# The order of work in a recurrent layer beside a mixture of experts: attention rearranged on all engines, squares and residual sum on ScalarE, first expert pair in four loads

**Profile.** How to read it: one execution, slowest core, us unless ns; L and a number is a source line. 1 busy time by engine, 2 the same in 40 slices (tenths; PEclk the granted TensorE clock), 3 DMA queues, 4 the chain that set the end, 5 groups by cost and what they waited for, 6 DMA issues and landing times.

```text
span 133.2 us, 2103 instructions
## 1 busy us (share of the span) xinstructions
PE 118.0 (89%) x614; PEld 76.6 (57%) x614; DVE 73.2 (55%) x260; ACT 64.3 (48%) x117; POOL 72.6 (55%) x85
## 2 busy tenths in 40 slices
PE   2979997999599891986999999999999999999980
PEld 1344646454144340432986987979779777564670
DVE  6689980887908879999441514425144231210382
ACT  4155997774789989964514042240422493000021
POOL 5004778777877878000076478777787777860000
PEclk9999999999999999999999999999999999999999
DMA  3999659781111111125068848568483111114984
GB/s 66 367 291 378 255 208 387 195 284 60 42 62 40 60 40 62 29 70 118 7 144 226 239 96 244 169 173 231 146 261 125 36 52 35 52 35 90 378 321 158
DMA packets 17691, 20.75 MB, mean 156 GB/s; under 512 B 2799, under 2 KB 13298, under 8 KB 17682
## 3 DMA queue, kind: packets, MB, share of 16 engines
q1 hardware_dynamic: 9730, 10.52, 25.6%
q10 hardware_dynamic: 5648, 5.90, 14.2%
q0 software_dynamic: 2304, 4.23, 9.6%
HBM read 10.61 MB, written 10.56 MB: 159 GB/s over the span
## 4 chain that ended last, share of the span: by engine, by line
PE 49%; DMA 13%; DVE 12%; issue 9%; ACT 7%; POOL 5%; POOLq 1%; ACTq 1%; DVEq 0%
PE ps L1064 13%; PE ps L1049 8%; PE ps L946 8%; PE ps L937 6%; POOL choice_rows L396 5%; DMA back<-choice_rows 5%; DVE gate_x L792 4%; PE ps L956 3%; DMA w<-w_d 3%; PE ps L927 3%; DMA x<-x_d 2%; PE ps L1039 2%; PE ps L1084 2%; ACT L445 2%; PE ps L917 2%
## 5 line engine op out<-in xcount | busy, mean ns | idle before, releaser
L396 POOL DMA_INDIRECT choice_rows<-ye,tags x40 | 38.9, 972 | 26.9 <-DVE ye L851 13.1
L387 POOL DMA_INDIRECT slot_rows<-rows,slot x32 | 31.8, 993 | 18.6 <-issue 10.1
L565 ACT ACTIVATE hid<-ps 128x640 f32<-128x640 f32 x14 | 9.8, 703 | 28.5 <-PE ps L1049 28.5
L956 PE MATMUL ps<-ones 128*128 128x512 bf16 x72 | 19.8, 411 | 2.4 <-POOL expert_id L370 2.4
L1064 PE MATMUL ps<-w,hid 128*128 128x128 f32 x168 | 21.3, 278 | 0.3 <-DMA w<-w_d 0.3
L1064 PEld LDWEIGHTS ps<-w,hid 128*128 128x128 f32 x168 | 19.8, 192 | 2.8 <-ACT hid L565 1.5
L1049 PE MATMUL ps<-xe_t,w 128*128 128x320 f32 x56 | 16.4, 437 | 0.0
L946 PE MATMUL ps<-proj,watt 128*128 128x512 f32 x32 | 14.5, 595 | 0.6 <-DVE gate_x L758 0.6
L956 PEld LDWEIGHTS ps<-ones 128*128 128x128 bf16 x72 | 7.4, 107 | 10.0 <-issue 2.5
L1049 PEld LDWEIGHTS ps<-xe_t,w 128*128 128x128 f32 x56 | 10.1, 190 | 3.6 <-DVE xe_t L809 0.2
L819 DVE COPY ye<-ps 128x256 f32<-128x256 f32 (+1 forms) x14 | 6.8, 491 | 9.8 <-PE ps L1064 9.4
(11 more groups left out here) (105 smaller groups left out, 174.3 us busy)
## 6 DMA issues: line engine op xcount, KB each, us to landing
w<-w_d ACTq DMA_DIRECT2D x16, 256.0 KB, 3.5
slot_rows<-empty_rows SPq DMA_DIRECT2D x5, 520.0 KB, 6.7
choice_rows<-zeros SPq DMA_DIRECT2D x1, 2048.0 KB, 9.7
xe<-slot_rows SPq DMA_DIRECT2D x15, 97.5 KB, 2.5
back<-choice_rows SPq DMA_DIRECT2D x4, 256.0 KB, 5.7
back<-choice_rows ACTq DMA_DIRECT2D x4, 256.0 KB, 6.1
xe<-slot_rows SPq DMA_DIRECT2D x15, 65.0 KB, 2.5
x<-x_d SPq DMA_DIRECT2D x3, 256.0 KB, 5.9
```

Source lines behind the costliest of these rows:

```text
L387: pool.indirect_dma_start(slot_rows, bass.IndirectOffsetOnAxis(slot[:, k, j:j + 1], 0), rows[:, j, 0:ROW], None, bounds_check=NSLOT - 1, o ...
L396: pool.indirect_dma_start(choice_rows, bass.IndirectOffsetOnAxis(tags[:, r, n:n + 1], 0), ye[:, r, n, :], None, bounds_check=last_id, oob_ ...
L565: nc.scalar.activation(hid[:, o, :, o * HALF:o * HALF + CAP], ps[:, HID[o]:HID[o] + FB, 0:CAP], ACT.Gelu).then_inc(s_gelu, 1)
L956: mm(bank(b), ones[:], ones[:].unsqueeze(1).to_broadcast([P, 4, P]), start=True, stop=True)
```

**Old kernel.**

| | before |
|---|---|
| time, median of 3 runs (lowest to highest) | 134.69 us (134.22 to 139.18) |
| the profiled execution: time | 135.0 us |
| its span in the trace | 133.2 us |
| TensorE busy | 118.0 us (89%) |
| VectorE busy | 73.2 us (55%) |
| ScalarE busy | 64.3 us (48%) |
| GpSimd busy | 72.6 us (55%) |
| clock granted to TensorE | full in all 40 slices |

**Task.**

```python
xn = layernorm(x)                                   # over the 128 values
# "attention": a two-way gated linear recurrence
xg = gelu(xn)
for d in (fwd, bwd):                                # bwd runs from the end of each sequence
    p = xg @ Wx[d] + bx[d]
    gate_x = sigmoid(p @ Wgx[d] + bgx[d])
    a = sigmoid(p @ Wga[d] + bga[d]) * sigmoid(a_logit[d])
    h[d] = scan(h = a * h_before + sqrt(1 - a * a) * gate_x * p)
    out[d] = h[d] @ Wo[d] + bo[d]
att = gelu((out[fwd] + out[bwd]) / 2 + xn) @ ld_W + ld_b + xn
# 16 experts, each token to its top 2, at most 320 places for each expert
probs = sigmoid(xn @ gate_w.T)
weights = top2(probs) / (sum + 1e-6)
ffn = sum over k of weights[k] * (gelu(xn @ w1[e_k]) @ w2[e_k])   # where a place was free
return x + att + ffn
```

**Modification.** The programs of ScalarE, VectorE and TensorE take the attention's steps in another order. The squares of chunks 0 and 1 go from VectorE to ScalarE, in one instruction for both directions. The sum of `x` and the normalised rows goes from one VectorE instruction to 16 on ScalarE (`base`), each a scale and a bias by token, between the experts. Rows of the fourth load are normalised on VectorE. The input GELU reads the transposed rows from PSUM. Projection of chunk 3 comes after the gates of chunk 2 on ScalarE and on TensorE. VectorE scans one direction of one chunk at a time. The rows of the first expert pair come by four loads in place of seven. Declarations and renamed waits are left out:

```diff
--- before.py
+++ after.py
...
@@ -311,11 +313,9 @@
 
             sp.wait_ge(s_sent, 16 * NT * K)
 
-            for g in range(2 * SHARED):
-                load_parts(0, 0, 0, g, g + 1, s_xe_early[g // 2])
-            load_parts(0, 0, 0, PARTS - 1, PARTS, s_xe_early[SHARED])
-            load_parts(0, 0, 1, 0, PARTS, s_xe_early[SHARED])
-            load_parts(0, 0, 1, 1, PARTS - 1, s_xe_early[SHARED])
+            for o in range(2):
+                for first in range(2):
+                    load_parts(0, 0, o, first, PARTS - first, s_xe_early[o])
             load_rows(0, 1)
             sp.sem_inc(s_tags_free, 2)
             sp.wait_ge(s_tags, 1)
@@ -458,8 +458,8 @@
                 nc.scalar.copy(xn_t[:, start * P:end * P], xnt_bank(i)).then_inc(s_xnt, 1)
 
             def gelu_in(c):
-                act.wait_ge(s_xnt, c + 2)
-                nc.scalar.activation(xg_t[:, chunk(c)], xn_t[:, chunk(c)], ACT.Gelu_apprx_tanh).then_inc(s_xg, 1)
+                act.wait_ge(s_xnt_ps, c + 2)
+                nc.scalar.activation(xg_t[:, chunk(c)], bank(GATE[c]), ACT.Gelu_apprx_tanh).then_inc(s_xg, 1)
 
             def project(c):
                 for d in range(2):
@@ -486,18 +486,17 @@
             normalise(2)
             root(3)
             copy_out(2)
-            normalise(3)
             root(4)
             load_table(ACT.Gelu_apprx_tanh)
             gelu_in(0)
-            copy_out(3)
             gelu_in(1)
-            gelu_in(2)
             act.wait_ge(s_wts, 32)
             project(0)
-            copy_out(4)
+            gelu_in(2)
+            copy_out(3)
             gelu_in(3)
             load_table(ACT.Sigmoid)
+            copy_out(4)
             project(1)
 
             nc.scalar.activation(aexp[:], cols[:, A_LOGIT:A_LOGIT + 2], ACT.Sigmoid).then_inc(s_aexp, 1)
@@ -505,21 +504,20 @@
             load_w1(0, 1)
             load_w2(0, 0)
 
-            def gates(c):
-                for d in range(2):
-                    for n, (dst, b) in enumerate(((bank(GATE[2 * d]), B_GX), (decay[:, d, chunk(c)], B_GA))):
-                        act.wait_ge(s_gate_ps, 4 * c + 2 * d + n + 1)
-                        nc.scalar.activation(dst, bank(GATE[2 * d + n]), ACT.Sigmoid,
-                                             bias=cols[:, b + d:b + d + 1]).then_inc(s_gate, 1)
+            def gates(c, d):
+                for n, (dst, b) in enumerate(((bank(GATE[2 * d]), B_GX), (decay[:, d, chunk(c)], B_GA))):
+                    act.wait_ge(s_gate_ps, 4 * c + 2 * d + n + 1)
+                    nc.scalar.activation(dst, bank(GATE[2 * d + n]), ACT.Sigmoid,
+                                         bias=cols[:, b + d:b + d + 1]).then_inc(s_gate, 1)
 
             def square(c):
 
                 act.wait_ge(s_a, 2 * c + 2)
-                nc.scalar.activation(norm[:, :, chunk(c)], decay[:, :, chunk(c)], ACT.Square).then_inc(s_sq, 2)
+                nc.scalar.activation(norm[:, :, chunk(c)], decay[:, :, chunk(c)], ACT.Square).then_inc(s_sq, 1)
 
             def norms(c):
 
-                act.wait_ge(s_sq, 2 * c + 2)
+                act.wait_ge(s_sq, c + 1)
                 if c == 0:
                     act.wait_ge(s_slot, len(GROUPS))
                 elif c == 2:
@@ -530,20 +528,29 @@
                     nc.scalar.activation(to, norm[:, ds, chunk(c)], ACT.Sqrt,
                                          scale=-1.0, bias=consts[:, 1:2]).then_inc(s_norm, 1)
 
-            gates(0)
-            act.wait_ge(s_top, len(GROUPS))
-            nc.scalar.activation(prob[:], top[:, :, 0:K].rearrange("p j k -> p k j"), ACT.Sigmoid).then_inc(s_prob, 1)
-            gates(1)
+            def probabilities():
+                act.wait_ge(s_top, len(GROUPS))
+                nc.scalar.activation(prob[:], top[:, :, 0:K].rearrange("p j k -> p k j"), ACT.Sigmoid).then_inc(s_prob, 1)
+
+            for d in range(2):
+                gates(0, d)
             project(2)
-            project(3)
+            gates(1, 0)
+            square(0)
+            gates(1, 1)
+            probabilities()
             load_table(ACT.Sqrt)
             norms(0)
+            square(1)
             norms(1)
             load_table(ACT.Sigmoid)
-            gates(2)
-            gates(3)
+            gates(2, 0)
+            gates(2, 1)
+            project(3)
+            gates(3, 0)
+            square(2)
+            gates(3, 1)
             load_table(ACT.Sqrt)
-            square(2)
             norms(2)
             square(3)
             norms(3)
@@ -566,6 +573,12 @@
                                      ps[:, HID[o]:HID[o] + FB, 0:CAP], ACT.Gelu).then_inc(s_gelu, 1)
 
 
+
+            def base(start, end):
+                act.wait_ge(s_coef, 2)
+                for j in range(start, end):
+                    nc.scalar.activation(acc[:, j, :], x[:, j, :], ACT.Identity, scale=rstd_1[:, j:j + 1],
+                                         bias=shift_all[:, j:j + 1]).then_inc(s_base, 1)
 
             def refill_first(it):
                 load_w1(it + 1, 0)
@@ -589,6 +602,8 @@
             expert(0, 2)
             expert(0, 3)
             refill_second(0)
+            base(*PIECES[PE_PIECES[0]])
+            base(*PIECES[PE_PIECES[1]])
 
             with act.Fori(1, NP // 2 - 1) as it:
                 expert(it, 0)
@@ -599,10 +614,15 @@
                 refill_second(it)
             it = NP // 2 - 1
             expert(it, 0)
+            base(*PIECES[PE_PIECES[2]])
             expert(it, 1)
             load_w2(it, 1)
+            base(*PIECES[PE_PIECES[3]])
             expert(it, 2)
+            base(*PIECES[DVE_PIECES[0]])
             expert(it, 3)
+            for n in DVE_PIECES[1:]:
+                base(*PIECES[n])
 
 
             act.wait_ge(s_weight, 1)
@@ -670,7 +690,7 @@
                 dve.wait_ge(s_std, i + 1)
                 nc.vector.reciprocal(rstd[:, js], std[:, js]).then_inc(s_rstd, 1)
                 dve.wait_ge(s_rstd, i + 1)
-                if 0 < i < 4:
+                if 0 < i < 3:
                     nc.vector.scalar_tensor_tensor(shift[:, js], mv[:, js, 0], -1.0, rstd[:, js],
                                                    ALU.mult, ALU.mult).then_inc(s_shift, 1)
 
@@ -734,16 +754,17 @@
             deviations(2)
             statistics(3)
             variances(3)
+            statistics(4)
+            variances(4)
             choose(1)
+            place(1)
             deviations(3)
-            statistics(4)
-            place(1)
-            variances(4)
+            deviations(4)
             choose(2)
-            deviations(4)
+            for i in (3, 4):
+                for j in range(*LOADS[i]):
+                    normalise(i, j)
             place(2)
-            for j in range(*LOADS[4]):
-                normalise(4, j)
             choose(3)
 
 
@@ -760,44 +781,48 @@
                     dve.wait_ge(s_gate, 4 * c + 2 * d + 2)
                     nc.vector.tensor_scalar(decay[:, d, chunk(c)], decay[:, d, chunk(c)], aexp[:, d:d + 1], 1.0,
                                             ALU.mult, ALU.min).then_inc(s_a, 1)
-                    if c < NC // 2:
-                        dve.wait_ge(s_a, 2 * c + d + 1)
-                        nc.vector.tensor_tensor(norm[:, d, chunk(c)], decay[:, d, chunk(c)], decay[:, d, chunk(c)],
-                                                ALU.mult).then_inc(s_sq, 1)
+
+            def scan(c, d):
+                lo, hi = c * CW, (c + 1) * CW
+                b = IN[c] + d
+                edge = 0 if d == 0 else SEQ - 1
+                dve.wait_ge(s_norm, 3 * (c // 2) + (d + 1 if c % 2 == 0 else 3))
+                root = bank(b) if NORM[c] is not None else norm[:, d, chunk(c)]
+                if NORM[c] is None:
+                    dve.wait_ge(s_h, 2 * (c - 1) + d + 1)
+                nc.vector.memset(decay[:, d, chunk(c)].rearrange("p (n s) -> p n s", s=SEQ)[:, :, edge], 0.0)
+                then_wait(nc.vector.tensor_tensor(bank(b), root, gate_x[:, d, chunk(c)], ALU.mult))
+                way, there = ((slice(lo, hi), slice(0, CW)) if d == 0 else
+                              (slice(hi - 1, lo - 1 if lo else None, -1), slice(CW - 1, None, -1)))
+                nc.vector.tensor_tensor_scan(gate_x[:, d, way], decay[:, d, way], ps[:, b, there], 0.0,
+                                             ALU.mult, ALU.add).then_inc(s_h, 1)
+
+            def coefficients():
+                nc.vector.tensor_scalar(rstd_1[:], rstd[:], 1.0, None, ALU.add).then_inc(s_coef, 1)
+                nc.vector.scalar_tensor_tensor(shift_all[:], mv[:, :, 0], -1.0, rstd[:],
+                                               ALU.mult, ALU.mult).then_inc(s_coef, 1)
+
+            def weights():
+                dve.wait_ge(s_prob, 1)
+                then_wait(nc.vector.scalar_tensor_tensor(prob_sum[:], prob[:, 0, :], W_EPS, prob[:, 1, :], ALU.add, ALU.add))
+                then_wait(nc.vector.reciprocal(prob_sum[:], prob_sum[:]))
```

(80 more changed lines are left out.)

**Outcome.** The kernel now needs 4.7% more time.

The changed kernel took 140.93 us (median of 4 runs, 140.44 to 142.4). Its time is 1.0472 times that of the kernel before, 95% interval 1.0403 to 1.0541.

What follows compares the result with a forecast made beforehand. GpSimd's forty returns set the end, so the attention's end counts: gates at 44.9 us, plus 1.4 and 3.6, put the last gate products 4.8 later; less 1.8 is 3.0, with 134.7 about 137.6 us, range 135.3 to 139.6.

Steps and rivals of the forecast that it cites:

- Its mechanism: ScalarE projects the fourth chunk behind the third chunk's gates; TensorE's 3.6 us of products wait for it, delaying the last gate products.
- its sum: Attention: gates end at 44.9 us, projection 1.4, products 3.6, last gate products 4.8 us later; less 1.8, 3.0 us later.
- returns carry a shift to the end whole: GpSimd: forty nearly gapless returns of 972 ns set the end, so a shift of the first expert's start reaches it whole.
- the residual sum was worth next to nothing on VectorE: Ahead of the first copies: removing VectorE's 2048-wide sum gains almost nothing, as ScalarE's last GELU and table load end about then.
- the third chunk's gates end 1.0 us earlier: ScalarE: without the projection and its 0.70 wait, but with a 1.04 square, they end at 44.9 instead of 45.99 us.
- the front of the attention might come 3 us or more earlier, the way to the other side: Earlier first projection and GELU from PSUM might bring the front 3 us forward, giving about 134.0 us; over 2% faster: 0.07.
- TensorE's products ahead of the last gates cost 3.6 us: TensorE: warm-up and doubled-input products, 40.94 to 44.54 us before, still take 3.6 us, now behind the late projection.
- 1.8 us come back because one scan of chunk 1 is done already: VectorE, end of attention: one scan done early saves 1.2 us, with a product of about 0.6.

**Why the prediction missed in size.**

**The main cause.** ScalarE's projection of the fourth chunk was moved behind the third chunk's gates, while TensorE still does a block of other products after that projection and before the fourth chunk's gate products: warm-up products, whose results are overwritten, and products that double the normalised input for the output sum. The last gate products started at 53.04 us instead of 45.10, and everything behind them followed. With the projection alone put back the kernel took 1.0056 times as long as before instead of 1.0472; with the projection alone made late in the kernel before, it took 1.0419 times as long. The prediction named this cause and the sign, 3.0 us and 137.6 us in all (134.7 and 3.0 make 137.7); measured were 140.93 us. Its mechanism was right; three terms of its sum were mis-sized, the price of that block above all.

**That returns carry a shift to the end whole: right.** The first of GpSimd's forty returns came 6.8 us later (73.36 against 66.56) and the last 7.5 us later (125.67 against 118.19).

**That the residual sum was worth next to nothing on VectorE: right.** With the projection put back and the sum on ScalarE, 5.7 us passed from the end of the last scan (62.30) to the first return (68.01); in the kernel before, with the sum of 2.27 us on VectorE, 6.0 us (60.52 to 66.56). ScalarE's last attention GELU and its table load run beside it: its first expert GELU started 3.3 us behind the last scan in both (65.62 and 63.84).

**That the third chunk's gates end 1.0 us earlier: not in the profiled execution.** They ended at 46.0 us in both traces, 1.1 us later than the 44.9 of the sum. The projection and its wait did leave ScalarE there: from the start of the second chunk's gates to the end of the third's it took 12.5 us instead of 14.3 (33.55 to 46.03, 31.73 to 45.99), although the square of chunk 0 (1.05 us) came in, which the sum left out; the third chunk's projection went ahead of that stretch. But the stretch began 1.8 us later, which the sum put at nothing. Its start differs from one execution to the next: in two other runs with the same order up to there it lay at 33.24 and 32.23 us, and the third chunk's gates ended at 45.7 and 44.7. So this step is off by something between nothing and 1.1 us.

**That the front of the attention might come 3 us or more earlier, the way to the other side: it came later.** ScalarE's first projection started at 19.64 us against 19.30, its first gate at 29.19 against 26.34. In three other runs with the same order at the front the first gate started between 27.61 and 29.46 us.

**That TensorE's products ahead of the last gates cost 3.6 us: the step that failed most.** They took 5.8. The price came from the kernel before, where TensorE came to them busy and the granted clock was 1.00. After the change TensorE stood idle for 6.0 us ahead of them, and the clock was 0.58 on the mean. The Trainium skill, "TensorE: Matmul & The Clock Gate", section "HAM oscillation — how this bites in real kernels", tells of that: a wait lets the clock fall, and the next products start at the half rate. This trace agrees (0.58 behind the 6.0 us). With 24 warm-up products put in the gap, the clock stayed at 1.00, the block took 3.5 us, 2.3 us went from the stretch, and the kernel took 138.47 us. The prediction moved a block and kept its price without asking what its engine does ahead of it.

**That 1.8 us come back because one scan of chunk 1 is done already: overrated.** The gate products came 7.9 us later and the last scan ended 7.1 us later (67.65 against 60.52), so about 0.8 came back. The last scans, of the kernel before (two directions merged) and of the changed kernel (one):

```profile
58.20 2.32 DVE L792 TENSOR_TENSOR_SCAN gate_x<-decay,ps 128x512 f32<-128x512 f32 x2
...
66.43 1.22 DVE L797 TENSOR_TENSOR_SCAN gate_x<-decay,ps 128x512 f32<-128x512 f32 x1
```

The scan of chunk 1 was done, but a product and a scan of one direction now take 1.87 us (from 60.08 to 61.95, for example), where a chunk's two directions took 3.50, or 1.75 each, and five of them still follow; and ScalarE's square of chunk 2 stands between the fourth chunk's two directions (a wait of 1.01 us on VectorE).

**The sum again.** Third chunk's gates to 46.0 us (predicted 44.9), projection 1.2 (1.4), block 5.8 (3.6): the last gate products start at 53.0 us (49.9), 7.9 us later than before (4.8). Less 0.8 (1.8) for the scan that is already done, the attention ends 7.1 us later (3.0). The medians of the whole kernel, 140.93 and 134.69 us (that of the three runs known at the prediction), differ by 6.2.

**What the rest is worth.** Squares on ScalarE, the other order of scans, the moved sum, the four loads and the other front together came to +0.56% (0.07 to 1.05%) with the projection put back. With it put back VectorE's last scan still ended at 62.30 us, 1.8 later than before, so the work taken from VectorE did not shorten the attention there. Two things stood against it. VectorE now runs a scan of chunk 1 (from 44.36 us) ahead of its product for the third chunk, which started at 45.50 us instead of 44.27; the last gate products wait for that product, and started at 46.31 instead of 45.10. And they took 5.37 us instead of 3.60, as the clock fell behind that wait. So in the profiled execution the gate products lost about 1.8 us to the clock. One of the ten executions kept a mean clock of 0.999 and was the shortest, 135.57 us against a median of 136.72; what the rest is worth at the full clock is not shown beyond that. What each of these parts does alone was not tried.

**What to carry to other kernels.**

In a kernel like this each engine works through its own program: before moving an instruction on one engine, list what stands between its consumer and the critical work on the next engine, since all of that moves too. A block priced in a stretch where TensorE was kept busy can be dearer behind a gap (5.8 us here instead of 3.6); look at the granted clock in the new place, or fill the gap. Two runs settled where the loss of a large reordering lay: one with a single moved step put back, one with that step alone moved in the old kernel.

**What the runs showed of the hardware.**

A shorter gap brought the clock down where a longer one did not. With the projection put back, TensorE waited 2.41 us at 46.31 us, and its next products ran at a mean of 0.68 of the clock:

```profile
43.80:46.30 2.50, 0.10 (x1) 0.02 (x1) 2.47 (x4) 2.49 (x6) 1.89 (x3) 1.00 0.16 53
46.30:51.60 5.30, 5.29 (x9) 2.26 (x10) 2.79 (x6) 3.09 (x5) 4.08 (x5) 0.68 0.15 50
```

(The columns: stretch; its length; busy time and number of instructions of TensorE's products, its weight loads, VectorE, ScalarE and GpSimd; granted clock; DMA.) In the kernel before TensorE waited 3.08 us ahead of its doubled-input products at 53.57 us, and the clock stayed at 1.00. With the projection alone made late in that kernel, it waited 3.08 us ahead of the same products, and the clock fell to 0.52 on the mean (58.24 to 60.28 us): two products took the time of four. The two timelines, of the kernel before and of that run, the second up to 60 us:

```profile
53.57 1.98 PE L950 MATMUL ps<-xn_t,twice 128*128 128x512 f32 x4 [3.08 <-DVE gate_x L792]
...
58.24 2.04 PE L950 MATMUL ps<-xn_t,twice 128*128 128x512 f32 x2 [3.08 <-DVE gate_x L792]
```

The kernel before did not always keep its clock either: over thirteen further executions the mean granted clock lay between 0.937 and 1.000. The length of a gap alone did not foretell it here; only the granted clock of the run did.
